# A cross-attention kernel: the transfer of G into the pair blocks is issued between the two halves of the diagonal transfers

## The edit

In SyncE's program, the two waits and the transfer of `g_stage` move from behind the eight diagonal transfers to the place between the four of the even groups and the four of the odd groups. Nothing else is touched.

```diff
                     wait(sp, s_scores, G * b)
                     wait(sp, s_kst03, b + 2)
                     for odd in range(2):
+                        if odd == 1:
+                            wait(sp, s_main, NPAIR * b)
+                            wait(sp, s_gstage, b + 2)
+                            sp.dma_start(main_rhs[n][:, :, D + 1:D + 1 + NIP + TOK],
+                                         g_stage[:, :].unsqueeze(1).broadcast_to([TOK, NPAIR, NIP + TOK])).then_inc(s_grep[n], 16)
                         for j in range(HG):
                             lo = 64 * odd + 16 * j
                             sp.dma_start(k_diag[n][32 * j:32 * j + 32, j, KT * odd:KT + (G - KT) * odd, :].bitcast(F32),
                                          k_stack[lo:lo + 16, 0:KT - odd, :].unsqueeze(1).broadcast_to(
                                              [16, 2, KT - odd, TOK])).then_inc((s_kd_even, s_kd_odd)[odd][n], 16)
 
-                    wait(sp, s_main, NPAIR * b)
-                    wait(sp, s_gstage, b + 2)
-                    sp.dma_start(main_rhs[n][:, :, D + 1:D + 1 + NIP + TOK],
-                                 g_stage[:, :].unsqueeze(1).broadcast_to([TOK, NPAIR, NIP + TOK])).then_inc(s_grep[n], 16)
```

## The program it belongs to

```python
# B = 16 batches, S = 128 queries, C = 160 channels; T = 124 text + 4 image tokens; H = 20 heads of Dh = 8
q = heads(hidden_states @ W_q)
k_t, v_t = heads(text_ehs @ W_k), heads(text_ehs @ W_v)
probs_t = softmax(einsum('bhsd,bhtd->bhst', q, k_t) * attn_scale)
text_out = einsum('bhst,bhtd->bhsd', probs_t, v_t)
k_ip, v_ip = heads(ip_ehs @ W_k_ip), heads(ip_ehs @ W_v_ip)
attn_scores = einsum('bhsd,bhnd->bhsn', q, k_ip) * attn_scale
qsem = _l2norm(einsum('bhst,bte->bhse', probs_t, text_ehs))
sem = einsum('bhse,bne->bhsn', qsem, _l2norm(ip_ehs))
probs_ip = softmax(attn_scores + 0.5 * sem) * spatial_mask[None, None, :, None]
out = text_out + einsum('bhsn,bhnd->bhsd', probs_ip, v_ip)     # heads joined again
out = out @ W_out + b_out + residual
```

## Baseline

| what | value |
|---|---|
| time, median of 3 runs | 249.46 us (247.46 to 250.62) |
| the profiled execution: its own time, its span | 248.73 us, 246.7 us |
| TensorE matmuls busy | 217.4 us (88%) |
| VectorE busy | 181.5 us (74%) |
| ScalarE busy | 168.1 us (68%) |
| GpSimd busy | 149.2 us (60%) |
| ScalarE `g_stage` L585 waited for the transfer `main_rhs<-g_stage` | 47.7 us in 15 times |
| VectorE `k_split` L792 waited for ScalarE `k_split` L590 | 32.2 us in 15 times |
| TensorE `main_ps` L961 waited for VectorE `small` L723 | 16.5 us in 15 times |
| `main_rhs<-g_stage`, issue to landing | 4.1 us, 16 times, 660.0 KB each |
| `k_diag<-k_stack`, issue to landing | 2.1 us (even), 2.0 us (odd), 60 times each, 48.0 and 32.0 KB |

### One profiled run, no edit

One profiled execution on the slowest core, in us unless ns is written; L12 is line 12 of the kernel. 1 busy time (PEld: TensorE's weight loads), 2 busy tenths in 40 slices (PEclk: granted clock), 3 DMA queues, 4 the chain that ended last, 5 costly groups with the idle time before them and its releaser, 6 DMA issues.

```text
span 246.7 us, 6905 instructions
## 1 busy us (share of the span) xinstructions
PE 217.4 (88%) x1589; PEld 197.3 (80%) x1589; DVE 181.5 (74%) x1147; ACT 168.1 (68%) x554; POOL 149.2 (60%) x255
## 2 busy tenths in 40 slices
PE   8969639949898997989999999999899999899984
PEld 8858629849888896979798888889797889888873
DVE  4727328568595959778695959596977879599894
ACT  2529247469595949688695969595968779597731
POOL 2241201705949495857769494949585876859780
PEclk9997997989999999999999999999999999999999
DMA  5331451622726354444527363635454453524101
GB/s 145 79 110 41 85 149 30 166 70 56 213 49 180 87 149 116 131 133 96 179 54 210 62 187 83 172 96 149 116 145 120 109 161 70 173 53 141 40 4 40
DMA packets 41580, 27.45 MB, mean 111 GB/s; under 512 B 8513, under 2 KB 39898, under 8 KB 41562
## 3 DMA queue, kind: packets, MB, share of 16 engines
q1 hardware_dynamic: 40922, 26.81, 41.1%
q10 hardware_dynamic: 640, 0.43, 0.7%
HBM read 10.06 MB, written 1.43 MB: 47 GB/s over the span
## 4 chain that ended last, share of the span: by engine, by line
DMA 26%; DVE 25%; PE 23%; issue 9%; ACT 6%; SPq 6%; POOL 3%; DVEq 1%; ACTq 0%; POOLq 0%
DMA main_rhs<-g_stage 26%; DVE junk L721 8%; PE main_ps L961 5%; PE main_ps L963 4%; PE pb L1024 4%; SPq L386 4%; DVE norm L721 3%; PE probsT_ps L943 3%; DVE negmax L786 3%; DVE small L723 3%; ACT k_split L590 2%; DVE oT L778 2%; PE main_ps L878 2%; PE score_ps L997 2%; POOL rnorm L509 1%
## 5 line engine op out<-in xcount | busy, mean ns | idle before, releaser
L620 ACT ACTIVATE probs<-score_ps,negmax 128x124 f32<-128x124 f32 x320 | 92.2, 397 | 1.7 <-DVE negmax L786 1.4
L961 PE MATMUL main_ps<-main_rhs,probsT 124*128 124x137 f32 x320 | 68.6, 296 | 17.0 <-DVE small L723 16.5
L721 DVE CUSTOM_DVE_ANT_0 junk<-main_ps,probs 128x124 f32<-128x124 f32 x320 | 77.8, 281 | 3.8 <-PE main_ps L963 3.7
L961 PEld LDWEIGHTS main_ps<-main_rhs,probsT 124*128 124x128 f32 x320 | 49.6, 193 | 24.1 <-DVE small L723 11.8
L963 PE MATMUL main_ps<-main_rhs,probsT 124*128 124x137 f32 x320 | 64.3, 283 | 0.0
L509 POOL TENSOR_TENSOR rnorm<-clamped,exponent 128x20 f32<-128x20 f32 x15 | 53.1, 3543 | 1.1 <-DVE clamped L706 1.1
L574 ACT ACTIVATE probsT<-probsT_ps 124x512 f32<-124x512 f32 x80 | 50.8, 636 | 3.8 <-PE probsT_ps L943 3.6
L786 DVE TENSOR_REDUCE negmax<-score_ps 128x4 f32<-128x496 f32 x80 | 53.1, 664 | 0.0
L963 PEld LDWEIGHTS main_ps<-main_rhs,probsT 124*128 124x128 f32 x320 | 49.8, 192 | 0.0
L943 PE MATMUL probsT_ps<-ident_sb,probs 128*124 128x128 f32 x320 | 49.3, 278 | 0.0
L943 PEld LDWEIGHTS probsT_ps<-ident_sb,probs 128*124 128x124 f32 x320 | 39.6, 142 | 6.3 <-issue 0.7
(11 more groups left out here) (162 smaller groups left out, 324.1 us busy)
## 6 DMA issues: line engine op xcount, KB each, us to landing
main_rhs<-g_stage SPq DMA_DIRECT2D x16, 660.0 KB, 4.1
vrep<-vip_d SPq DMA_DIRECT2D x13, 320.0 KB, 3.5
k_diag<-k_stack SPq DMA_DIRECT2D x60, 48.0 KB, 2.1
ctxT_sb<-ctxT SPq DMA_DIRECT2D x16, 124.0 KB, 2.7
k_diag<-k_stack SPq DMA_DIRECT2D x60, 32.0 KB, 2.0
xT_sb<-xT SPq DMA_DIRECT2D x16, 80.0 KB, 2.1
xn_sb<-xn SPq DMA_DIRECT2D x15, 80.0 KB, 2.0
out<-out_sb SPq DMA_DIRECT2D x15, 80.0 KB, 3.5
```

Of the source, the lines that this page charges most:

```text
L620: last = act.activation(probs[p][:, h, :], score_ps[(p * G + g) % 2][:, j * TOK:j * TOK + T], ACT.Exp, bias=negmax[p][:, h:h + 1])
L721: dve.tensor_tensor_reduce(junk[:, 2 * r + a, :], u, probs[wb][:, h, :], 1.0, 0.0, ALU.mult, ALU.add, norm2[wb][:, h:h + 1])
L961: pe.matmul(main_ps[r][:, 0:MAIN], probsT[mp][:, 2 * r, :], blk[:, RW - MAIN:RW], start=True, stop=True)
```

## Measured

The kernel now needs 10.0% less time.

The change takes the kernel from 249.44 us to 224.98 us (medians of four runs each; ratio 0.900, 95% interval 0.892 to 0.909): 24.5 us faster. The profiled execution took 225.02 us, with a span of 223.0 us (before 246.7).

The account below looks back on a forecast made before the run. The prediction took the loop through SyncE's queue to pace the windows, with TensorE setting the pace after the change. 249.5 - 15 - 2 gives 232.5 us, raised to 233.5 us for remaining handover; range 227.5 to 241.

Parts of the forecast that it names:

- G waits for its turn in the queue and not for the products that must end first: SyncE's queue: the last product G's wait asks for ends at 97.18 us, 4.4 us before G is issued.
- ScalarE is released by TensorE afterwards: ScalarE's copy of the next G: G, V and K products release it near 103.6; about 2.1 of 2.86 us leave.
- a window can gain only TensorE's idle time: Each window: 0.99 + 0.21 = 1.2 us idle before TensorE sets the pace; 1.15 us taken for each of 13.
- The first two windows may add 2 to 4 us: First two windows, TensorE less full: may keep most of the 2.7 us of queue time, adding 2 to 4 us.
- 15 us were put down for thirteen windows: Windows: 1.15 us gained in each of 13, 15 us off the starting 249.5 us.
- The extra 1 us that was added for a handover between VectorE and TensorE: Some of the VectorE to TensorE handover will stay, so the forecast went from 232.5 to 233.5 us.
- The odd diagonals behind G may cost a few tenths: Odd diagonals issued 0.66 us later behind G's 660 KB, landing by about 104.8; may cost a few tenths.
- the feared way to end slower: Odd diagonals queue behind G's bytes; each window's second score waits over 2 us; about 256 us; slower had 0.02.

## Looking back

### Why the direction was right and the size wrong

**The main cause.** Before the change each window (the stretch that scores one batch and prepares the next) ran round a loop: `k_stack`, eight diagonal issues on SyncE's queue (the transfers of `k_stack` into the diagonal blocks of `k_diag`, 5.1 to 5.6 us), the issue of G, its landing 4.1 us later, and only then ScalarE's copy of the next G into the one buffer, the K split and the next `k_stack`. With G behind four issues instead of eight the loop is shorter than TensorE's own work, and TensorE, at 11.83 us a window instead of 13.3 us, sets the pace. Four runs show it. With a second `g_stage` buffer and the order of the kernel before, ScalarE's wait for G's landing vanished, a middle window took 11.86 us, and the time was 221.65 us. With six diagonals ahead of G the wait came back in every window, a window took 12.35 us, and the time was 233.91 us. With half of TensorE's G, V and K products left out, the kernel before gained nothing (250.03 us against 248.73 us beside it), while the changed one fell from 224.98 to 219.4 us.

**The forecast held that G waits for its turn in the queue and not for the products that must end first: right.** In the changed kernel G goes out at 111.84 us, right behind the fourth issue, which ends at 111.67 us.

**It held that ScalarE is released by TensorE afterwards, with about 2.1 of 2.86 us of waiting gone: right in ten of 15 windows.** Its wait before the copy is 0.83 us in a middle window and ends with the G, V and K products; in the window that was read before, it was 2.86 us and ended with the transfer. In the five other windows ScalarE still waits for the transfer, 14.4 us in all.

**It held that a window can gain only TensorE's idle time: right, but that idle time was mis-sized. This is one of the two steps that failed.** The forecast took 0.99 + 0.21 = 1.2 us from the matmul rows of one window and put 1.15 us on each of thirteen. Twelve middle windows gained 18.00 us, 1.50 us each; the window that was read went from 13.73 us to 11.83 us, a gain of 1.90 us. The idle time was there to be read, but in the rows of the weight loads. For the same window of the kernel before they say:

```profile
98.68 0.57 PEld L1024 LDWEIGHTS pb<-wout_sb,oT 81*128 81x128 f32 x4 [0.45 <-DVE oT L778]
...
107.45 0.30 PEld L961 LDWEIGHTS main_ps<-main_rhs,probsT 124*128 124x128 f32 x2 [1.23 <-DVE small L723]
109.67 0.30 PEld L961 LDWEIGHTS main_ps<-main_rhs,probsT 124*128 124x128 f32 x2 [0.26 <-DVE small L723]
```

That is 0.45 + 1.23 + 0.26 = 1.94 us. In the changed kernel the first of these stops is still there in each middle window, as 0.16 to 0.18 us, and the other two are gone:

```profile
111.29 0.57 PEld L1025 LDWEIGHTS pb<-wout_sb,oT 81*128 81x128 f32 x4 [0.17 <-DVE oT L779]
```

So the weight loads account for about 1.77 of the 1.90 us that this window gained. The window was also not a usual one: eight of the twelve took 13.3 us before the change. In the next one, 109.67 to 122.96 us, the matmul rows show less:

```profile
112.41 0.81 PE L1024 MATMUL pb<-wout_sb,oT 81*128 81x160 f32 x4 [0.21 <-DVE oT L778]
120.73 0.50 PE L961 MATMUL main_ps<-main_rhs,probsT 124*128 124x137 f32 x2 [0.55 <-DVE small L723]
```

and its weight loads:

```profile
112.41 0.57 PEld L1024 LDWEIGHTS pb<-wout_sb,oT 81*128 81x128 f32 x4 [0.45 <-DVE oT L778]
...
120.73 0.30 PEld L961 LDWEIGHTS main_ps<-main_rhs,probsT 124*128 124x128 f32 x2 [0.79 <-DVE small L723]
...
122.95 0.30 PEld L961 LDWEIGHTS main_ps<-main_rhs,probsT 124*128 124x128 f32 x2 [0.26 <-DVE small L723]
```

0.76 us by the matmuls and 1.50 us by the weight loads, against a gain of 1.46 us. That the forecast's 1.15 us came as near as it did is luck: it was read low, but from one of the long windows. The matmul rows hide part of every stop and all of the short one: a product is recorded as 0.28 us long, while in full flow the next starts 0.12 us after it, so a stop of up to 0.16 us shows no gap. The Trainium skill, "Perfetto Trace Analysis", section "Tensor Engine Instruction (MATMUL, LD_WEIGHTS)", says that the end of a matmul in the profile is computed from its size and not observed. The trace agrees, with 0.76 us of idle time in the matmul rows where the window gained 1.46 us. The section "Identifying the Most-Contended Engine" of the same page of the Trainium skill advises judging TensorE's headroom by the busy share of its weight loads; here their idle time, 1.50 us, came near the gain.

**"The first two windows may add 2 to 4 us", with 2 us in the sum: too little. This is the other step that failed, and the larger miss.** They gained 7.20 us. The forecast itself spoke of 2.7 us of queue time in each. G's issue comes 2.54 and 2.58 us sooner after the first diagonal, which is 5.1 us. Most of the rest is TensorE's clock. In the kernel before TensorE stood still for 4.13 us while the loop waited for G; the granted clock then fell. Its matmul timeline has the stop in brackets:

```profile
36.47 0.80 PE L961 MATMUL main_ps<-main_rhs,probsT 124*128 124x137 f32 x2 [4.13 <-DVE small L723]
```

The busy time of the engines in stretches of the same kernel shows the clock, third number from the end of each row:

```profile
36.00:38.00 2.00, 1.53 (x7) 1.56 (x8) 2.00 (x12) 1.52 (x5) 0.00 (x0) 0.53 0.02 4
38.00:40.00 2.00, 2.00 (x12) 1.82 (x12) 1.43 (x12) 0.90 (x4) 0.00 (x0) 0.61 0.00 0
...
54.00:56.00 2.00, 2.00 (x11) 1.82 (x11) 1.86 (x13) 1.43 (x6) 0.00 (x0) 0.50 0.00 0
```

In the changed kernel TensorE's longest stop there is 1.55 us, and the clock stayed at full, as the first of these stretches shows for it:

```profile
36.00:38.00 2.00, 2.00 (x18) 1.77 (x17) 2.00 (x14) 1.69 (x6) 0.00 (x0) 1.00 0.00 0
```

From the four head products (the `main_ps` products right ahead of the stacking of K) to the first diagonal issue the kernel before took 3.19 us (36.47 to 39.66), the changed one 2.01 us (34.86 to 36.87), so about 1.2 us of that window is clock; in the second window the same stretch gives about 0.6 us (52.55 to 55.13, against 46.95 to 48.89). Together with the queue's 5.1 us that makes 6.9 of the 7.20 us. The rest is in the second window: there G landed 5.9 us after its issue in the kernel before and 4.3 us in the changed one, which loses most of these 1.6 us again before its head products. The split between queue and clock is an estimate from these rows. The Trainium skill, "TensorE: Matmul & The Clock Gate", section "HAM oscillation — how this bites in real kernels", describes a TensorE that waits for transfers and comes back at the low clock; the trace of the kernel before agrees, with 0.50 to 0.61 of full behind the long stops.

The clock's share, about 1.8 us, is not a sure effect of the change. In the changed kernel with half of the G, V and K products left out, TensorE's stop at the same place is also 1.55 us, and the clock fell (the row of the matmul timeline, then the stretch behind it):

```profile
33.69 0.50 PE L998 MATMUL score_ps<-k_diag,q_stack 128*128 128x512 f32 x1 [1.55 <-DMA k_diag<-k_stack]
36.00:38.00 2.00, 2.00 (x11) 1.82 (x10) 1.75 (x12) 1.26 (x5) 0.00 (x0) 0.50 0.00 0
```

In the kernel with two `g_stage` buffers it fell behind a stop whose wait ended with another transfer than G's:

```profile
34.89 0.47 PE L1044 MATMUL pa<-ident_r_sb,k_split 128*128 128x128 f32 x3 [2.40 <-DMA k_split<-kip_d]
36.00:38.00 2.00, 2.00 (x12) 2.00 (x12) 1.21 (x7) 2.00 (x9) 0.16 (x1) 0.55 0.20 33
```

With six diagonals ahead of G the stop was 2.05 us, and the clock stayed at 1.00. The length of the stop alone does not say whether the clock falls.

**The sum.** 15 us were put down for thirteen windows, where the twelve middle ones gave 18.0 us, and 2 us for the first two, where 7.2 us came; a start and an end that differ by 1.5 us go the other way. The extra 1 us that was added for a handover between VectorE and TensorE was hardly there: TensorE's wait for VectorE at the head products is 0.6 us in the whole changed kernel, and what stays is the 0.17 us a window at `oT`. These four make 3.0 + 5.2 - 1.5 + 1.0 = 7.7 us; the spans of the two profiled executions differ by 23.7 us and the medians by 24.5 us, which is the rest of the 8.5 us.

**The odd diagonals behind G may cost a few tenths, or over 2 us a window in the feared way to end slower: neither came in the middle windows.** They land 3.0 us after their issue instead of 2.0. In the middle windows TensorE never waits for them. In the first two windows and the last it does. The waits of the changed kernel for all diagonals, weight loads and matmuls:

```profile
PEld score_ps L998 <- DMA k_diag<-k_stack: 5.7, 4, 1.8
...
PE score_ps L998 <- DMA k_diag<-k_stack: 4.7, 4, 1.6
```

Three of the four waits, 1.55, 0.67 and 1.49 us, are for odd diagonals, 3.7 us; the fourth, 1.02 us, is for even ones and stood in the kernel before as well (1.0 us). So the order cost 3.7 us of waiting outside the middle windows, more than the few tenths of the forecast. The kernel with two `g_stage` buffers, where the odd diagonals keep their place, waits 1.4 us for diagonals, and its last stretch is 30.1 us instead of 31.2; that is about 1.1 of the 2.7 us by which its span is shorter than the changed kernel's. Another 1.75 us lie ahead of the first diagonal issue. G's first transfer is issued 0.48 us sooner there, for a cause not looked into, and about 1.2 us are the same wait for the single buffer, ahead of the first window. ScalarE's copy of the second G in the changed kernel, and in the kernel with two buffers:

```profile
17.65 0.28 ACT L586 ACTIVATE g_stage<-pa 128x128 f32<-128x128 f32 x1 [4.25 <-DMA main_rhs<-g_stage]
...
15.95 0.28 ACT L585 ACTIVATE g_stage<-pa 128x128 f32<-128x128 f32 x1 [3.03 <-PE pa L873]
```

The change leaves that wait alone; the second buffer takes it away.

### What to carry to other kernels

Follow a transfer's issue back through its queue: where a single buffer makes an engine wait for the landing, each issue ahead of it (0.6 to 0.7 us here, all eight 5.1 to 5.6 us) is paid once per turn of the loop, and moving the transfer up or doubling the buffer gives it back until the next engine sets the pace. What a shorter loop can gain is the idle time of that engine. For TensorE read it from the weight loads, and in a usual window: of 1.46 us gained the matmul rows showed 0.76 and the weight loads 1.50 us. Price the first windows by themselves: they gained 7.2 us where twelve middle ones gained 18.0, and their stops can also cost the clock.

### What the runs showed of the hardware

A transfer of `k_stack` into the diagonal blocks that is issued behind G's 660 KB occupied SyncE's queue for longer: four took 3.42 us behind it and 2.51 us ahead of it, and all eight ahead of it 5.09 us, and G itself needed 4.3 us instead of 4.1 to land. The order of issues on one queue thus changes the price of each, by 0.8 to 0.9 us for the four odd diagonals here. After 4.1 us without a matmul TensorE came back at a granted clock of 0.53 of full, mostly the lower level of 1.2 GHz, and `main_ps` products took 0.80 us for two that took 0.47 us in the changed kernel. In other kernels of this case the clock fell to 0.50 to 0.55 after recorded stops of 1.55 and 2.40 us, and stayed at 1.00 after stops of 1.55 and 2.05 us.
